# Exponent arguments of the first batch's four mLSTM tiles made by TensorE in the score banks

## What was changed

For tiles 0 to 3 the arguments A[t] - M[s] are a product of TensorE with five contraction rows per bank: four rows of A against a pattern of ones, and a row of -1 against M. The product is written to the four banks that later hold the scores of the same tile; ScalarE takes the exponential from there for each bank, GpSimd masks in four parts, and the scores are written to the bank after its exponential. The next tile's products wait for the weights of this one, bank by bank. The rows are loaded to SBUF in stage 0, along with the first two tiles of ctx; GpSimd's constants also move to stage 0. The broadcasts `Mb` start with tile 4. To make room, some buffers no longer overlap those of stage 0.

```diff
@@ buffers
+        a1c = Arena(nc, max(a1a.at, a1b.at))
+        first_rows = Arena(nc, a1c.at + 4 * NH * 2 * P)
+        M_rows = first_rows("M_rows", [P, NG, S])
+        A_rows = first_rows("A_rows", [P, S])
+        Mb = a1c("Mb", [P, 2, NH, 2 * P])
@@ SyncE
+            def load_A():
+                for i in range(HPG):
+                    sp.dma_start(A_rows[DH * i:DH * i + HPG], Aq[i:NH:HPG]).then_inc(A_loaded, 16)
+
+            def load_M():
+                for i in range(HPG):
+                    sp.dma_start(M_rows[DH * i + HPG:DH * i + HPG + 1], M_dram[i:NH:HPG].unsqueeze(0)).then_inc(M_loaded, 16)
...
+            sp.wait_ge(rows_ready, 1)
+            load_cx(0)
+            load_cx(1)
             sp.wait_ge(aM_ready, 1)
             sp.dma_start(M_dram, Mq[:, :]).then_inc(M_stored, 16)
+            load_A()
+            sp.wait_ge(M_stored, 16)
+            load_M()
             sp.wait_ge(exps_ready, 1)
             sp.dma_start(W_dram, WQ[:, :]).then_inc(W_stored, 16)
-            sp.wait_ge(M_stored, 16)
+            sp.wait_ge(A_loaded, 16 * HPG)
             sp.wait_ge(W_stored, 16)
             stage_end(sp, 0)
...
+            load_WQ(0)
+            load_Mb(CPB)
+            for t in range(2, NT):
...
+                if t == CPB:
+                    load_Mb(CPB + 2)
+                if t >= CPB + 4 and t % 2 == 0:
+                    load_Mb(t)
@@ GpSimd
             def causal(t):
                 p = t % 2
+                if t < CPB:
+                    for i in range(HPG):
+                        pool.wait_ge(exps_made, HPG * t + i + 1)
+                        pool.affine_select(out=Dm[:, p, i::HPG], in_=Dm[:, p, i::HPG], compare_op=ALU.is_ge, fill=0.0,
+                                           base=0, pattern=[[0, NG], [1, P]], channel_multiplier=-1).then_inc(D_ready, 1)
...
             for t in range(NT):
-                some_args(t)
+                if t >= CPB:
+                    some_args(t)
@@ ScalarE
+            def first_decays(t):
+                p = t % 2
+                if t >= 2:
+                    act.wait_ge(C_ready, HPG * (t - 1))
+                for i in range(HPG):
+                    act.wait_ge(args_done, HPG * t + i + 1)
+                    act.activation(Dm[:, p, i::HPG], BANK[i].rearrange("p (j s) -> p j s", j=NG), ACT.Exp).then_inc(exps_made, 1)
...
-            for t in range(2):
-                decays(t)
+            first_decays(0)
             for t in range(NT):
                 if t >= 1:
                     squares(t - 1)
+                if t + 1 < CPB:
+                    first_decays(t + 1)
                 keep_hT(t)
                 if t % CPB < CPB - 1:
                     spread_state(t)
-                if t + 2 < NT:
+                if CPB <= t + 2 < NT:
                     decays(t + 2)
@@ VectorE
                 for i in range(HPG):
+                    dve.wait_ge(D_ready, D_at(t, i))
                     dve.scalar_tensor_tensor(out=Cm[:, p, i::HPG, :], in0=BANK[i].rearrange("p (j s) -> p j s", j=NG), scalar=QSCALE,
                                              in1=Dm[:, p, i::HPG, :], op0=ALU.mult, op1=ALU.mult).then_inc(C_ready, 1)
...
-            exponents(0)
-            exponents(1)
@@ TensorE
+            def args_of(t):
+                b, c, p = place(t)
+                for i in range(HPG):
+                    rows = slice(DH * i, DH * i + HPG + 1)
+                    if t >= 1:
+                        pe.wait_ge(C_ready, HPG * (t - 1) + i + 1)
+                    cs = slice(c * P, (c + 1) * P)
+                    pe.matmul(BANK[i].rearrange("p (j s) -> p j s", j=NG), A_rows[rows, cs], M_rows[rows, :, cs], start=True, stop=True).then_inc(args_done, 1)
@@ scores_of
+                        if b == 0 and j == 0:
+                            pe.wait_ge(exps_made, HPG * t + i + 1)
@@ order on TensorE
-            pe.wait_ge(consts_ready, 2)
+            pe.wait_ge(M_loaded, 16 * HPG)
+            pe.wait_ge(A_loaded, 16 * HPG)
+            args_of(0)
             scores_of(0)
-            for t in range(NT):
+            for t in range(CPB):
+                if t >= 1:
+                    turn_heads(t - 1)
+                if t + 1 < CPB:
+                    args_of(t + 1)
+                    state_of(t)
+                if t > 0:
+                    earlier(t)
+                within(t)
+                scores_of(t + 1)
+            for t in range(CPB, NT):
                 if t % CPB < CPB - 1:
                     state_of(t)
                 if t % CPB > 0:
                     earlier(t)
-                if t >= 1:
-                    turn_heads(t - 1)
+                turn_heads(t - 1)
                 if t + 1 < NT:
                     scores_of(t + 1)
                 within(t)
```

More of the change, by code:

```diff
@@ L176, in build @@
         a1b = Arena(nc, a1.at)
-        Mb = a1b("Mb", [P, 2, NH, 2 * P])
-        WQb = a1b("WQb", [P, NG, S])
-        cx = a1b("cx", [P, 2, E])
         w = a1b("w", [P, 2, NH, DH])
@@ L185, in build @@
         Sc = a1b("Sc", [P, NG, DH])
-        St = a1b("St", [P, NG, HPG, DH])
         sq = a1b("sq", [P, NH, DH])
         hTs = a1b("hTs", [P, NG, P])
-        turn = a1b("turn", [P, HPG, V1])
         den = a1b("den", [P, NT, NH])
@@ L192, in build @@
         rec = a1b("rec", [P, NT, NH])
+        a1c = Arena(nc, max(a1a.at, a1b.at))
[3 more added lines that the diff above has]
+        Mb = a1c("Mb", [P, 2, NH, 2 * P])
+        WQb = a1c("WQb", [P, NG, S])
+        cx = a1c("cx", [P, 2, E])
+        St = a1c("St", [P, NG, HPG, DH])
+        turn = a1c("turn", [P, HPG, V1])
         a2 = Arena(nc, keep.at)
@@ L303, in build @@
         Mb_loaded = [sem(f"Mb_loaded{p}") for p in range(2)]
+        rows_ready, A_loaded, M_loaded = [sem(n) for n in ("rows_ready", "A_loaded", "M_loaded")]
         WQ_loaded = sem("WQ_loaded")
         qk_done, intra_done, st_done = sem("qk_done"), sem("intra_done"), sem("st_done")
-        dve_args, pool_args, act_decays, decays_made, D_ready = [sem(n) for n in ("dve_args", "pool_args", "act_decays", "decays_made", "D_ready")]
+        dve_args, pool_args, act_decays, decays_made, D_ready, args_done, exps_made = [sem(n) for n in ("dve_args", "pool_args", "act_decays", "decays_made", "D_ready", "args_done", "exps_made")]
         w_ready, kw_ready, qs_ready, C_ready = [sem(n) for n in ("w_ready", "kw_ready", "qs_ready", "C_ready")]
@@ L368, in place, with from_Mb, Mb_tile, Mb_part @@
             return t // CPB, t % CPB, t % 2
+        def from_Mb(t):
+            return t - CPB
+        def Mb_tile(t, hs):
+            return Mb[:, t // 2 % 2, hs, t % 2 * P:(t % 2 + 1) * P]
+        def Mb_part(t):
+            return Mb_loaded[t // 2 % 2], 16 * (t // CPB)
+        def D_at(t, i):
+            return HPG * t + i + 1 if t < CPB else HPG * CPB + from_Mb(t) + 1
         def states(t):
@@ L483, in _, with load_Mb @@
                 sp.dma_start(ctxTb[:, b], ctxT[b].rearrange("(k p) s -> p k s", p=P)).then_inc(ctxT_loaded[b], 16)
+            def load_A():
[4 more added lines that the diff above has]
+                    sp.dma_start(M_rows[DH * i + HPG:DH * i + HPG + 1], M_dram[i:NH:HPG].unsqueeze(0)).then_inc(M_loaded, 16)
+            def load_Mb(t):
+                b, c, p = place(t)
+                if t == CPB + 2:
+                    sp.wait_ge(args_done, HPG * CPB)
+                if t >= CPB + 4:
+                    sp.wait_ge(dve_args, from_Mb(t) - 2)
+                    sp.wait_ge(pool_args, from_Mb(t) - 2)
+                    sp.wait_ge(act_decays, from_Mb(t) - 2)
+                sp.dma_start(Mb[:, t // 2 % 2],
+                             M_dram[b * 32:b * 32 + NH, c * P:(c + 2) * P].unsqueeze(0).to_broadcast([P, NH, 2 * P])).then_inc(Mb_loaded[t // 2 % 2], 16)
@@ L485, in _, with load_cx, load_WQ @@
+            def load_cx(t):
+                b, c, p = place(t)
+                sp.dma_start(cx[:, p], ctx[b, c * P:(c + 1) * P, :]).then_inc(cx_loaded[p], 16)
+            def load_WQ(b):
+                for i in range(HPG):
+                    sp.dma_start(WQb[DH * i:DH * (i + 1)], W_dram[b * 32 + i:b * 32 + NH:HPG, :].unsqueeze(0).to_broadcast([DH, NG, S])).then_inc(WQ_loaded, 16)
+            sp.wait_ge(rows_ready, 1)
+            load_cx(0)
+            load_cx(1)
             sp.wait_ge(aM_ready, 1)
@@ L495, in _ @@
                 b, c, p = place(t)
[L496 to L505, removed]
@@ L506, in _ @@
-                sp.dma_start(cx[:, p], ctx[b, c * P:(c + 1) * P, :]).then_inc(cx_loaded[p], 16)
-                if c == 0:
[L508 to L511, removed]
+                sp.wait_ge(w_ready, t - 1)
+                sp.wait_ge(kw_ready, states(t - 2) + 1 if (t - 2) % CPB < CPB - 1 else states(t - 2))
@@ L512, in _ @@
+                load_cx(t)
+                if c == 0:
+                    sp.wait_ge(qs_ready, (CPB - 1) * b)
+                    load_WQ(b)
+                if t == CPB:
+                    load_Mb(CPB + 2)
```

(52 more changed lines are left out.)

## The computation

```python
log_f_cum = cumsum(log_sigmoid(fg))
log_D = where(ltr, log_f_cum[s] - log_f_cum[t], -inf) + ig[t]
max_log_D = max(log_D, axis=-1, keepdims=True)
D = exp(log_D - max_log_D)
qk = einsum('bhsd,bhtd->bhst', qh, kh) / sqrt(dh)
C = qk * D
normalizer = maximum(abs(C.sum(-1, keepdims=True)), exp(-max_log_D))
h = einsum('bhst,bhtd->bhsd', C / (normalizer + EPS), vh)
```

## Baseline

| | |
|---|---|
| median of 3 runs | 1410.23 us (1407.82 to 1420.01) |
| profiled execution | 1412.16 us, span 1410.4 us |
| TensorE busy | 1225.8 us, 87% of the span |
| GpSimd busy | 813.3 us, 58% |
| VectorE busy | 788.1 us, 56% |
| ScalarE busy | 688.9 us, 49% |
| DMA | 232.92 MB, mean 165 GB/s |
| 66 to 83 us (before the first tile's weights) | DMA share 0.92, TensorE busy 2.75 us, granted clock 0.55 |
| 83 to 110 us | DMA share 0.82, TensorE busy 18.63 us, granted clock 0.78 |

### One profiled run, no edit

One profiled execution on the slowest core, in us unless ns is written; L12 is line 12 of the kernel. 1 busy time (PEld: TensorE's weight loads), 2 busy tenths in 40 slices (PEclk: granted clock), 3 DMA queues, 4 the chain that ended last, 5 costly groups with the idle time before them and its releaser, 6 DMA issues. The chain is left out here.

```text
span 1410.4 us, 21733 instructions
## 1 busy us (share of the span) xinstructions
PE 1225.8 (87%) x7395; PEld 1018.2 (72%) x7395; DVE 788.1 (56%) x1218; ACT 688.9 (49%) x1122; POOL 813.3 (58%) x467
## 2 busy tenths in 40 slices
PE   5356736977999999999982899999999999999999
PEld 2246625866888888888762687878878787878887
DVE  5458895596444544544446458554774578562223
ACT  1446636645667666676652343633343433532331
POOL 0079843125767767666624278637864678635562
PEclk9769877999999999999996899999999999999999
DMA  7188610322899999999975244126521453123321
GB/s 251 46 243 246 201 57 21 120 75 68 267 287 297 298 274 297 286 299 284 263 241 179 89 149 146 50 75 221 171 86 46 157 202 134 45 76 119 105 90 45
DMA packets 100867, 232.92 MB, mean 165 GB/s; under 512 B 14400, under 2 KB 30784, under 8 KB 100800
## 3 DMA queue, kind: packets, MB, share of 16 engines
q1 hardware_dynamic: 88160, 190.59, 41.8%
q0 software_dynamic: 12640, 41.43, 10.4%
HBM read 198.42 MB, written 33.55 MB: 164 GB/s over the span
## 5 line engine op out<-in xcount | busy, mean ns | idle before, releaser
L713 POOL TENSOR_TENSOR gu_lo<-gu_raw,gu_hi 128x1536 fp32r<-128x1536 f32 x49 | 171.0, 3491 | 116.1 <-ACT gu_hi L916 106.8
L767 POOL TENSOR_TENSOR wgu_lo<-wgu_raw,wgu_hi 128x2048 fp32r<-128x2048 f32 x31 | 143.8, 4640 | 140.6 <-ACT wgu_hi L1035 140.6
L1656 PE MATMUL pB<-gu_hi,x_hi 128*128 128x384 f32 x440 | 160.7, 365 | 2.8 <-POOL gu_lo L713 2.4
L1658 PE MATMUL pB<-gu_hi,x_lo 128*128 128x384 f32 x440 | 150.8, 343 | 0.0
L1657 PE MATMUL pB<-gu_lo,x_hi 128*128 128x384 f32 x440 | 150.7, 343 | 0.0
L1565 DVE TENSOR_TENSOR fsg<-fsg,pB 128x512 f32<-128x512 f32 x64 | 42.6, 682 | 171.3 <-ACT fsg L1089 171.3
L1375 DVE TENSOR_TENSOR x_lo<-pA,x_hi 128x512 fp32r<-128x512 f32 x99 | 68.3, 691 | 121.1 <-ACT x_hi L928 121.0
L1486 DVE SCALAR_TENSOR_TENSOR X<-G,ck,X 128x512 f32<-128x512 f32 x56 | 114.6, 2047 | 37.7 <-DMA G<-Ys,slot 36.3
L777 POOL TENSOR_TENSOR fh_lo<-fsg,fh_hi 128x512 fp32r<-128x512 f32 x64 | 84.6, 1345 | 79.7 <-ACT fh_hi L1094 79.5
L733 POOL DMA_INDIRECT xr<-Xt,rowtok x94 | 98.9, 1052 | 22.7 <-issue 18.1
L1089 ACT ACTIVATE fsg<-pA 128x512 f32<-128x512 f32 x64 | 37.8, 596 | 149.9 <-PE pB L1658 149.6
(11 more groups left out here) (354 smaller groups left out, 3309.3 us busy)
## 6 DMA issues: line engine op xcount, KB each, us to landing
gu_raw<-gate_upT SPq DMA_DIRECT2D x49, 768.0 KB
Ys<-yo SPq DMA_DIRECT2D x94, 256.0 KB, 4.6
Mb<-M_dram SPq DMA_DIRECT2D x8, 2048.0 KB, 12.0
wgu_raw<-w_gateT SPq DMA_DIRECT2D x32, 512.0 KB, 3.6
wgu_raw<-w_upT SPq DMA_DIRECT2D x32, 512.0 KB, 4.5
wdn_raw<-w_downT SPq DMA_DIRECT2D x32, 512.0 KB, 3.7
dn_raw<-downT SPq DMA_DIRECT2D x98, 128.0 KB
dn_raw<-downT SPq DMA_DIRECT2D x49, 192.0 KB
```

Of the source, the lines that this page charges most:

```text
L713: pool.tensor_tensor(gu_lo[:, p], gu_raw[:, p], gu_hi[:, p].bitcast(F32), ALU.subtract).then_inc(gw_lo, 1)
L767: pool.tensor_tensor(wgu_lo[:, p], wgu_raw[:, p], wgu_hi[:, p].bitcast(F32), ALU.subtract).then_inc(wgu_lo_made, 1)
L1656: pe.matmul(out_, ah, bh, start=c == 0, stop=False)
L1658: ins = pe.matmul(out_, al, bh, start=False, stop=c == n - 1)
```

## Expected

The mLSTM stage's start was taken to wait for M's broadcast. First weights 11.5 us earlier, then four 8.2 us tiles less 1.1 us, put the fifth tile's weights 8.7 us earlier; most reaching the end gave 1402 us, range 1395 to 1409.

## On the chip

New time over old: 1.0126, so slower.

| | before | after |
|---|---|---|
| median | 1410.23 us (1407.82 to 1420.01, 5 runs) | 1431.84 us (1424.68 to 1434.25, 5 runs) |
| profiled execution, span | 1412.16 us, 1410.4 us | 1424.68 us, 1422.7 us |
| fifth tile's weights (VectorE) | 111.92 us | 104.39 us |
| first operation of the next stage on VectorE | 203.2 us | 222.8 us |
| VectorE idle for broadcasts of M | 18.4 us | 28.5 us |

The change made the kernel slower by 1.3%: the ratio of after to before is 1.0126, with a 95% interval of 1.0096 to 1.0155. The profiled execution of after is the lowest of its five. In the kernel before, the mLSTM stage lasts until its barrier at about 203 us, and not until 192 us: the next stage's first issue on SyncE is at 203.14 us.

The account below looks back on a forecast made before the run.

Parts of the forecast that it names:

- later stages start behind barriers: After the mLSTM stage: most of the 8.7 us gained at the fifth tile's weights should reach the kernel's end.
- The start: Start of the mLSTM stage: without the broadcast's transfer, first weights start at about 71.5 us, 11.5 us earlier.
- The chain through the shared banks: First four mLSTM tiles: arguments and scores share banks, nothing runs ahead; 8.2 us a tile, 1.1 us less for the last.
- The way in which it was to end on the other side: First mLSTM tiles: cold clock and waits between banks make the chain 11 us a tile; time 1413 us.

## Looking back

### Why the prediction was wrong

**The main cause.** The prediction was 1402 us, 8.2 us faster than before; measured were 1431.84 us, 21.6 us slower. Beside what it was meant to do, the change moved the broadcasts of M for tiles 8, 10, 12 and 14 within SyncE's loop: all four behind the tile's load of ctx and its wait, and those for tiles 8 and 12, the first of a batch, also behind the load of `WQb`, the batch's broadcast of W. In these traces SyncE issues its loads in the order of the program, so for tiles 8 and 12 the 2 MB broadcast then stands behind a wait for the last scaled queries of the batch before, which GpSimd makes just before it needs the broadcast itself: they end at 122.38 us, `WQb` is issued at 122.41 us and tile 8's broadcast at 124.27 us. It needs 12.4 us to be of use; VectorE has nothing to do for 12.67 us and GpSimd for 11.87 us, until 136.6 us, and for tile 12 VectorE idles 12.19 us more. With that one call put back in its old place, and all the rest of the change kept, the kernel took 1405.22 us instead of 1431.84 us; with that one call moved in the kernel before, it took 1440.77 us instead of 1411.47 us.

**The step that failed.** The prediction worked out when the fifth tile's weights start, 8.7 us earlier, and then said that "later stages start behind barriers, so most of that should reach the end". That passed over the eleven tiles between: it took them, which keep the broadcasts, to run as before, and gave the new order of issues no term. The diff shows otherwise: the old loop issued the broadcast at the head of a tile's turn, the new one at its end, behind `wait_ge(qs_ready, ...)`. Measured, the lead of 7.5 us at the fifth tile had become a lag of 222.8 - 203.2 = 19.6 us at the first operation of the next stage. The barriers were not at fault: with the one call put back, a lead of 5.8 us at the fifth tile was still 5.2 us at the next stage.

**The start: right.** The first weights were put at 71.5 us, from the products, four exponentials and the scores; they started at 71.84 us, against 83.02 us before. Counted from the stage's first issue on SyncE that is 5.64 us, in all three profiled kernels with this start, against 16.97 us before. GpSimd's masks, which the sum left out, ended at 71.75 us, with the scores (71.6 us), and added nothing to speak of.

**The chain through the shared banks: right in its order and its total, the total in part by luck.** It was put at 8.2 us a tile and 7.1 us for the last, 31.7 us in all; the four steps from 71.84 to 104.39 us took 8.99, 8.91, 7.82 and 6.83 us, 32.6 us in all. The first step has no earlier part, for which the sum counted 1.4 us, but ran at a granted clock of 0.50, where the scores took 2.1 us (counted with 1.4) and the product within the tile 1.9 us (counted with 1.25); the third, at a clock of 1.00, was shorter than put, with 1.2 and 1.1 us for these two. The errors nearly cancel. The fifth tile's weights were put at 103.2 us and came at 104.39 us. So the gain there was 7.5 us, not 8.7.

**The way in which it was to end on the other side: not this one.** It was a chain of 11 us a tile from TensorE's low clock and waits between banks. The granted clock was 0.60 from 66 to 83 us and 0.94 from 83 to 110 us, and no step took over 9 us. The slower end came from a transfer's issue, which the prediction did not list at all.

**What the idea is worth.** With the old order of issues the changed kernel is 0.9949 of before (interval 0.9917 to 0.998), 1411.47 - 1405.22 = 6.3 us faster, near the 8.2 us that the prediction gave the whole change. For the part that it covered, the sum came out within that interval.

**On issuing early.** Issued 17.2 us ahead of its use, as with the one call in its old place, the broadcast for tile 8 cost no wait; issued when the arguments were wanted, as in the changed kernel, it cost its whole flight of about 12 us. The Trainium skill, page "DMA: Bandwidth & Descriptors", section "Rules for kernel authors", advises to issue a DMA early and to wait for its semaphore late; these two traces agree with it. The kernel's code waits late enough: what came late was the issue, held by a wait that belonged to another transfer.

**Open.** In the profiled execution of the changed kernel the lag of 19.6 us at the end of the mLSTM stage is 12.3 us at the end of the span (1422.7 against 1410.4 us), part of it regained among the routed experts, where the first gather of rows starts 18.3 us late (345.0 against 326.7 us) and the last 14.7 us late (728.7 against 714.0 us). The other four executions took 1430.24 to 1434.25 us, so this may belong to this execution alone; its cause stays open.

### What to carry to other kernels

When a diff touches a loop that issues transfers, write the new order of issues and waits beside the old one, also for the iterations that it claims to leave alone: SyncE issued its loads in program order in every trace here, so a load inherits every wait ahead of it. Put a load ahead of the waits of other loads as soon as its own buffer is free, and check its lead against its time of flight. A lead won early in a stage must be followed to the stage's end before it is counted.

### What the runs showed of the hardware that was not expected

Taking two of the eight 2 MB broadcasts away made the other six land little sooner. From issue to landing they took 10.7 to 13.0 us before (median 12.0) and 9.8 to 12.4 us after (median 11.7), though the DMA share of the stretch from 83 to 110 us fell from 0.82 to 0.54. The slowest of the kernel before, 16.7 us, was one of the two taken away.

Of TensorE's clock: in the changed kernel the granted clock stood at 0.50 of full speed, the lower of its two levels (1.2 of 2.4 GHz), from 70 to 81 us, although TensorE was busy for 10.05 of those 11 us. It was 0.78 in the mean from 81 to 90 us and 1.00 from 90 to 110 us. In the kernel before, where TensorE was busy for 2.09 us from 70 to 81 us, it stood at 0.50 until 90 us and was 0.87 from 90 to 110 us.
